# A graph layer's edge sort: parts of 14, 64 and 22 batches instead of 16, 64 and 20

## The chip, the cores and the metric

The kernel runs on one core of a Trainium2 chip. The metric is the time of one execution on the device in microseconds (us). Engines: PE is TensorE's matmul (PEld its weight load), DVE is VectorE, ACT is ScalarE, POOL is GpSimd, SP is SyncE, which here only issues DMAs. DMAs that SP issues go on queue q1, those of ACT on q10, those of POOL on q0.

## The reference

There are 3125 nodes and 103,125 edges, each edge with a row of 32 floats and with a node number `src`, in no order. The rows are reduced per node, and a small network runs over the result:

```
seg_sum = segment_sum(edge_attr, src)          # 3125 x 32
seg_max = segment_max(edge_attr, src)          # 3125 x 32, 0 where the node has no edge
seg_mean = seg_sum / max(count, 1)
h = relu(concat([seg_sum, seg_max, seg_mean, u], 1) @ W1 + b1)
out = layernorm(x + h @ W2 + b2)               # 3125 x 64
```

## The kernel before

The edges are sorted by node with a counting sort, and the sorted rows are then scanned. 128 edges are a tile, 8 tiles a batch, 10 batches a group; there are 100 batches (0 to 99), and a rest of 6 tiles that counts as batch 100. The batches are split into three parts, `PARTS = [16, 64, 20]`, and each part is sorted into a DRAM tensor of its own, so that the first parts can be scanned while the last is still being sorted. `FIRST` holds the first batch of each part (0, 16, 80, 100).

**Count.** For each batch of a part DVE writes one-hot rows of the node numbers (L849, L853) and PE sums them (L654). In part 0 the low half of the one-hots comes from POOL (`lo_off`, L434) and ACT (L550, L554) instead. From the sums comes the table where each node's run starts (L972 to L978). Nothing of a part can be placed before its table is there. The 64 batches of part 1 are counted while the batches of part 0 are placed, four or five per batch, as `AHEAD` says.

**Place.** For each batch PE, ACT and DVE work out the place in the sorted order of each of its 1024 edges. DVE's last step is L899, which writes `place`, a ring of 10 batches. It waits until batch b-10 is out of the ring (`scattered` is at least b-9).

**Scatter.** POOL issues one indirect DMA (L447) per tile, 806 in all, which writes 128 rows of 128 bytes from `rows` to `sorted_d`. Before the DMAs of batch b its sequencer waits for the places (L461), at the first batch of each half of a group for the rows themselves (L463, `rows_in`, two halves of five batches), and counts the batch as begun (L464). After the DMAs of batch b its sequencer waits for those of batch b-2 to land and adds one to `scattered` (L454), so that `scattered` reaches n when the DMAs of batch n+1 have been handed over and batch n-1 has landed. For the document, *T80* is the moment at which `scattered` reaches 80, and *T78* that at which it reaches 78. Groups of POOL's plan that stand alone (`("scatter", 0, 1)`) are written out, the others are loops.

**SP's queue.** SP issues, strictly in the order of its program, the loads of `rows` (`load_rows(g)`: two halves of 640 KB, each once the same half of group g-1 has been scattered) and the loads of sorted chunks for the scan (`load_chunk(s, c)`: 2 MB, the first of a part once the whole part is scattered; every chunk once the buffer is free, which for the third and fourth chunk of part 1 is after the first and second have been scanned).

**Scan, mend, fetch.** DVE scans each chunk (64 scans, L1111 and L1113), ACT writes it to `scanned_d` (L604), the carries between partitions are worked out (`carry`), POOL fetches the rows to mend (L480), and then fetches by indirect DMA each node's last row in each part (L489, 75 in all). The network and the norm follow, piece by piece, behind the last 25 fetches.

The order of the steps on PE, ACT and DVE is written by hand in `PLAN` (numbers of `place` are pairs of batches), that of POOL in `POOL_PLAN`.

Of the kernel before, what the change touches and what calls it, by code (L numbers as in the profile page):

```python
# [41 lines left out]
GB = 10  # L42
# [8 lines left out]
RT = REST_T + (TAIL > 0)  # L51
TILES = MAIN + RT
PAD = P * RT - REST
PARTS = [16, 64, 20]
NP_ = len(PARTS)
SLOT = BT + 1
NODE_P = 125
# [8 lines left out]

FIRST = [sum(PARTS[:s]) for s in range(NP_ + 1)]
assert FIRST[-1] == N_BATCH and all(b % 2 == 0 for b in FIRST)
KEPT = FIRST[1]
AHEAD = [FIRST[1] + (FIRST[2] - FIRST[1]) * max(b - 1, 0) // (KEPT - 1) for b in range(KEPT + 1)]  # L70
LATE = 2
M = [PARTS[s] * BT + (RT if s == NP_ - 1 else 0) for s in range(NP_)]
CHUNKS = []
for _m in M:
# [16 lines left out]

PLAN = [("count", 0), ("place", 0, 8), ("count", 1), ("load", 0), ("place", 8, 12), ("heads", 0), ("place", 12, 15),
        ("scan", 0, 0), ("place", 15, 16), ("carry", 0), ("place", 16, 20),
        ("load", 1), ("place", 20, 25), ("mend", 0), ("place", 25, 33), ("count", 2), ("place", 33, 36), ("heads", 1),
        ("place", 36, 40), ("place", 40, 45),
        ("scan", 1, 0), ("place", 45, 46), ("scan", 1, 1), ("place", 46, 47), ("scan", 1, 2), ("place", 47, 48),
        ("scan", 1, 3), ("carry", 1), ("load", 2),
        ("place", 48, 50), ("rest",), ("heads", 2), ("residual",), ("mend", 1), ("scan", 2, 0), ("scan", 2, 1), ("carry", 2),  # L100
# [1 line left out]
EARLY_J = 20  # L102


POOL_PLAN = [("scatter", 0, 1), ("scatter", 1, 2), ("scatter", 2, 4), ("mend", 0), ("scatter", 4, 6), ("scatter", 6, 8),
             ("scatter", 8, 10), ("rest",), ("mend", 1), ("fetch", 0, 0, 1), ("landed",), ("fetch", 0, 1, NODE_J),
             ("fetch", 1, 0, EARLY_J), ("mend", 2), ("fetch", 1, EARLY_J, NODE_J), ("fetch", 2, 0, NODE_J)]

# [4 lines left out]
for _s, _c in enumerate(CHUNKS):  # L113
    assert [p[2] for p in PLAN if p[:2] == ("scan", _s)] == list(range(len(_c)))


def gnn_kernel(nc, x, src, edges, u, w1, b1, w2, b2, out):
# [8 lines left out]
    with ExitStack() as ctx:  # L126
        def sb(name, shape, dt=F32):
            return ctx.enter_context(nc.sbuf_tensor(name, shape, dt))
# [45 lines left out]
        place = sb("place", [P, GB, BT], U32)  # L174
# [153 lines left out]
        def batches(s):  # L328

            return FIRST[s], FIRST[s + 1], s == NP_ - 1  # L330
# [17 lines left out]
        @block.sync  # L348
        def _(sp):
            key_main = src[0:P * MAIN].rearrange("(p t) -> p t", p=P)  # L350
            sp.dma_start(key_i[:, 0:EARLY], key_main[:, 0:EARLY]).then_inc(key_first, 16)
            sp.dma_start(key_i[:, EARLY:MAIN], key_main[:, EARLY:MAIN]).then_inc(key_loaded, 16)
            sp.dma_start(key_i[:, MAIN:MAIN + REST_T],
                         src[P * MAIN:N_EDGES - TAIL].rearrange("(p t) -> p t", p=P)).then_inc(key_loaded, 16)
            sp.wait_ge(made, 1)
            sp.dma_start(key_i[0:TAIL, TILES - 1:TILES],
                         src[N_EDGES - TAIL:N_EDGES].rearrange("(p t) -> p t", t=1)).then_inc(key_tail, 16)

            edge_main = edges[0:P * MAIN, :].rearrange("(p t) f -> p (t f)", p=P)

            def load_rows(g):

                for h in range(2):
                    if not (isinstance(g, int) and g == 0):
                        sp.wait_ge(scattered, g * GB - GB + HALF * h + HALF)
                    n = HALF * BT * FE
                    sp.dma_start(rows[:, HALF * h:HALF * h + HALF, :, :].rearrange("p a b c -> p (a b c)"),
                                 edge_main[:, bass.ds(g * (2 * n) + h * n, n)]).then_inc(rows_in[h], 16)

            load_rows(0)  # L370

            sp.dma_start(w1_s[:, :], w1[0:3 * FE, :]).then_inc(w_loaded, 16)
            sp.dma_start(w1_u[:, :], w1[3 * FE:3 * FE + 1, :]).then_inc(w_loaded, 16)
            sp.dma_start(u_s[:, :], u[0:1, :]).then_inc(w_loaded, 16)
            sp.dma_start(b1_s[:, :], b1.rearrange("(p a) -> p a", a=1)).then_inc(w_loaded, 16)
            sp.dma_start(w2_s[:, :], w2).then_inc(w_loaded, 16)
            sp.dma_start(b2_s[:, :], b2.rearrange("(a n) -> a n", a=1)).then_inc(w_loaded, 16)
            sp.dma_start(x_s[:, :, :].rearrange("p a b -> p (a b)"),
                         x.rearrange("(p j) f -> p (j f)", p=NODE_P)).then_inc(x_loaded, 16)

            def load_chunk(s, c):

                k = FIRST_CHUNK[s] + c
                if c == 0:
                    sp.wait_ge(scattered, batches(s)[1] + (s == NP_ - 1))
                    if s == NP_ - 1:
                        sp.wait_ge(pad_out, 16)
                if k >= 2:
                    sp.wait_ge(scanned, k - 1)
                a, b = CHUNKS[s][c]  # L390
                sp.dma_start(xs[:, k % 2, 0:b - a, :].rearrange("p a b -> p (a b)"),
                             sorted_d[s].rearrange("(p m) f -> p (m f)", p=P)[:, a * FE:b * FE]).then_inc(xs_in[k % 2], 16)

            for s in range(NP_):
                g0, g1 = FIRST[s] // GB, FIRST[s + 1] // GB
                lo_g = 1 if s == 0 else g0 + 1
                hi_g = min(g1 + 1, N_GROUPS)
                if hi_g > lo_g:  # L400
                    with sp.Fori(lo_g, hi_g) as g:
                        load_rows(g)
                if s == NP_ - 1:

                    sp.wait_ge(scattered, N_BATCH - GB + 1)
                    sp.dma_start(rows[:, 0, 0:REST_T, :].rearrange("p a b -> p (a b)"),
                                 edges[P * MAIN:N_EDGES - TAIL, :].rearrange("(p t) f -> p (t f)", p=P)).then_inc(rest_in, 16)
                    sp.dma_start(rows[0:TAIL, 0, REST_T, :], edges[N_EDGES - TAIL:N_EDGES, :]).then_inc(rest_in, 16)
                if s == 0:
                    sp.wait_ge(const_ready, 2)  # L410
                    for k in range(NP_):
                        sp.dma_start(scanned_d[k][P * M[k]:P * M[k] + 1, :], blank[:, :]).then_inc(blank_out, 16)
                for c in range(len(CHUNKS[s])):
                    load_chunk(s, c)


            for k, (a, b) in enumerate(blocks):
                sp.wait_ge(o_ready, k + 1)
                sp.dma_start(out.rearrange("(p j) f -> p j f", p=NODE_P)[:, a:b, :], o_s[:, a:b, :]).then_inc(out_done, 16)
            sp.wait_ge(out_done, 16 * NB)  # L420
# [3 lines left out]
        def _(pool):  # L424
# [59 lines left out]
            def fetch_nodes(s, j0, j1):  # L484
                if j0 == 0:
                    pool.wait_ge(mend_out, 16 * (s + 1))
                    pool.wait_ge(blank_out, 16 * NP_)
                for j in range(j0, j1):
                    pool.indirect_dma_start(  # L489
                        out=got[:, s - 1, j, :] if s else feat[:, j, 0:FR], out_offset=None, in_=scanned_d[s],  # L490
                        in_offset=bass.IndirectOffsetOnAxis(ap=at_n[:, s, j:j + 1], axis=0)).then_inc(
                            fetch_last[[j < b for _, b in blocks].index(True)] if s == NP_ - 1 else fetch_in[s][j >= EARLY_J], 16)

            for step in POOL_PLAN:
                if step[0] == "scatter":
# [23 lines left out]
        def _(act):  # L519
# [46 lines left out]

            for step in PLAN:
                if step[0] == "count":
# [77 lines left out]
        def _(pe):  # L646
# [55 lines left out]
            rings = carries = tables = 0  # L702
            for step in PLAN:
                if step[0] == "count":
# [138 lines left out]
        def _(dve):  # L843
# [107 lines left out]
            rings = 0  # L951
            for step in PLAN:
                if step[0] == "count":
# [287 lines left out]
```

## Time and profile before

| | |
|---|---|
| median of 3 runs | 1173.69 us (1172.6 to 1173.74) |
| the profiled execution | 1171.49 us |
| its span in the trace | 1169.7 us |
| POOL busy | 874.7 us (75%) |
| DVE busy | 738.6 us (63%) |
| PE busy | 591.0 us (51%) |
| ACT busy | 386.2 us (33%) |

The span runs from the first to the last instruction of the trace; 1.8 us of the execution's own time lie around it. Busy time leaves out the 0.30 us that POOL needs between two DMAs, so a POOL that issues without a pause shows 7 tenths. Times within the trace are counted from the span's start.

### The profile page before, as it was taken

What the parts mean: (1) busy time and instruction counts of PE and PEld (TensorE: products, weight loads), DVE (VectorE), ACT (ScalarE), POOL (GpSimd) and SP (SyncE); (2) the same over time, 40 slices, a digit from 0 to 9 for tenths busy, and PEclk for the clock granted to TensorE, in tenths of its full rate; (3) what the DMA queues carried; (4) which work ended last, traced back from release to release, by engine and by line L of the source; (5) the groups of instructions that cost most, each with busy time, mean ns of one, the idle gap of its engine ahead of it and who ended that gap; (6) DMA issues with size and microseconds to landing.
All of it is one profiled execution on the core that took longest, in us unless ns stands there. A gap on an engine that the chain in (4) does not pass through costs nothing.

```text
span 1169.7 us, 19548 instructions
## 1 busy us (share of the span) xinstructions
PE 591.0 (51%) x5869; PEld 504.8 (43%) x5869; DVE 738.6 (63%) x1923; ACT 386.2 (33%) x1883; POOL 874.7 (75%) x909
## 2 busy tenths in 40 slices
PE   7899976544754444444437747644413321610036
PEld 6788875443744333444336616534302220500014
DVE  8999977788634443334449657444349999753913
ACT  6444445333643333333321605433302220500003
POOL 4777777777777777777777777777777777777774
PEclk9999999965555555555555555555555555555568
DMA  2010102014010101011010101101045553203511
GB/s 92 14 37 14 37 15 98 23 35 177 17 36 13 35 13 38 16 32 35 13 35 14 35 13 35 36 13 35 13 179 229 222 188 124 71 13 116 212 27 46
DMA packets 37431, 71.62 MB, mean 61 GB/s; under 512 B 17287, under 2 KB 31520, under 8 KB 35714
## 3 DMA queue, kind: packets, MB, share of 16 engines
q1 hardware_dynamic: 6226, 28.50, 7.1%
q0 software_dynamic: 28288, 15.81, 6.0%
q10 hardware_dynamic: 2864, 26.67, 5.8%
q8 instruction: 25, 0.41, 0.1%
q14 instruction: 28, 0.23, 0.1%
HBM read 30.33 MB, written 40.59 MB: 61 GB/s over the span
## 4 chain that ended last, share of the span: by engine, by line
POOL 67%; issue 23%; DMA 4%; DVE 3%; PE 2%; POOLq 1%; ACT 0%; DVEq 0%
POOL sorted L447 64%; POOL got L489 3%; DMA sorted<-rows,place 2%; DVE rs L1111 1%; DVE rs L1113 1%; PE misc_p L654 1%; DMA xs<-sorted 1%; DMA got<-scanned,at_n 0%; DMA scanned<-rs 0%; POOLq L461 0%; POOL mended L480 0%; POOLq L464 0%; POOLq L454 0%; POOLq L126 0%; POOLq L453 0%
## 5 line engine op out<-in xcount | busy, mean ns | idle before, releaser
L447 POOL DMA_INDIRECT sorted<-rows,place x806 | 788.5, 978 | 255.8 <-issue 244.5
L541 ACT ACTIVATE rank_of<-match 128x128 bf16<-128x128 f32 x806 | 209.6, 291 | 332.4 <-PE match L689 217.7
L698 PE MATMUL entry_p<-part,hot_t 95*128 95x33 bf16 x806 | 112.6, 242 | 277.3 <-DVE part L885 277.2
L688 PE MATMUL match<-hot_t 128*128 128x128 bf16 x806 | 175.9, 304 | 97.6 <-ACT hot_t L530 97.6
L698 PEld LDWEIGHTS entry_p<-part,hot_t 95*128 95x128 bf16 x806 | 96.4, 125 | 292.5 <-DVE part L885 291.9
L541 ACT ACTIVATION_READ_ACCUMULATOR rank_of<-match 128x1 f32 x806 | 180.0, 223 | 0.0
L689 PE MATMUL match<-before,ident_b 128*128 128x128 bf16 x806 | 177.9, 307 | 0.0
L899 DVE TENSOR_TENSOR place<-base,rank 128x8 f32 (+2 forms) x101 | 17.5, 173 | 244.0 <-POOLq L454 201.0
L688 PEld LDWEIGHTS match<-hot_t 128*128 128x128 bf16 x806 | 112.0, 141 | 120.6 <-issue 109.6
L525 ACT COPY steps<-steps_p 95x264 f32<-95x264 f32 (+1 forms) x101 | 37.9, 376 | 260.3 <-PE steps_p L667 260.3
L530 ACT COPY hot_t<-hot_tp 128x1024 bf16<-128x1024 bf16 (+1 forms) x101 | 102.0, 1010 | 47.4 <-PE hot_tp L673 47.4
L689 PEld LDWEIGHTS match<-before,ident_b 128*128 128x128 bf16 x806 | 114.8, 142 | 0.3 <-issue 0.3
L699 PE MATMUL entry_p<-part,hot_t 95*128 95x33 bf16 x806 | 113.4, 243 | 0.0
L699 PEld LDWEIGHTS entry_p<-part,hot_t 95*128 95x128 bf16 x806 | 99.7, 127 | 0.0
L673 PE MATMUL hot_tp<-ident_b,hot 128*128 128x128 bf16 x678 | 88.0, 310 | 0.0
L879 DVE TENSOR_TENSOR_SCAN runs<-const_p,steps 95x297 f32<-95x297 f32 x101 | 78.0, 772 | 3.5
L849 DVE TENSOR_TENSOR hot_c<-const_p,hi_b 128x760 bf16<-128x760 f32 (+1 forms) x85 | 79.8, 939 | 0.3 <-issue 0.3
L849 DVE TENSOR_TENSOR hot<-const_p,hi_b 128x760 bf16<-128x760 f32 (+1 forms) x85 | 79.8, 938 | 0.0
L654 PE MATMUL misc_p<-hot_c 128*95 128x33 bf16 x678 | 67.1, 247 | 18.3 <-DVE hot_c L853 17.5
L654 PEld LDWEIGHTS misc_p<-hot_c 128*95 128x95 bf16 x678 | 60.6, 191 | 27.8 <-DVE hot_c L853 20.0
L673 PEld LDWEIGHTS hot_tp<-ident_b,hot 128*128 128x128 bf16 x678 | 72.2, 150 | 0.0
L667 PE MATMUL steps_p<-hot 128*95 128x33 bf16 x678 | 71.5, 273 | 1.1
(173 smaller groups left out, 921.4 us busy)
## 6 DMA issues: line engine op xcount, KB each, us to landing
scanned<-rs ACTq DMA_DIRECT2D x5, 4096.0 KB, 16.5
sorted<-rows,place POOLq DMA_INDIRECT x806, 2.1
rows<-in_edge_attr SPq DMA_DIRECT2D x20, 640.0 KB
xs<-sorted SPq DMA_DIRECT2D x5, 2048.0 KB, 13.8
scanned<-rs ACTq DMA_DIRECT2D x1, 4288.0 KB, 12.8
xs<-sorted SPq DMA_DIRECT2D x1, 2144.0 KB, 8.4
scanned<-rs ACTq DMA_DIRECT2D x1, 1024.0 KB
got<-scanned,at_n POOLq DMA_INDIRECT x50, 2.4
```

The lines of the kernel that those rows point to most:

```text
L447: pool.indirect_dma_start(out=sorted_d[s], out_offset=bass.IndirectOffsetOnAxis(ap=place[0:n, slot, t:t + 1], axis=0), in_=rows[0:n, slot, ...
L530: nc.scalar.copy(hot_t[:, par, 0:nt, :].rearrange("p a b -> p (a b)"), hot_tp[:, 0:nt * P]).then_inc(hot_t_ready, 1)
L541: ins = nc.scalar.activation(rank_of[:, par, t, :], match[h][:, (t % (BT // 2)) * P:(t % (BT // 2) + 1) * P], ACT.Relu, accum_out=rank[:, ...
L654: ins = nc.tensor.matmul(misc_p[0:HI, 0:LO], one_hot[:, t, 0:HI], one_hot[:, t, HI:P], start=first and t == 0, stop=final and t == nt - 1)
L667: ins = nc.tensor.matmul(by_tile[:, :, t], one_hot[:, t, 0:HI], one_hot[:, t, HI:P], start=True, stop=True)
L673: ins = nc.tensor.transpose(hot_tp[:, t * P:(t + 1) * P], one_hot[:, t, :], ident_b[:, :])
L688: nc.tensor.matmul(o, hot_t[:, par, t, :], hot_t[:, par, t, :], start=True, stop=False)
L689: ins = nc.tensor.matmul(o, ident_b[:, :], before[:, :], start=False, stop=True)
L698: nc.tensor.matmul(o, hot_t[0:HI, par, t, :], part1[0:HI, par, :, t], start=True, stop=False)
L699: ins = nc.tensor.matmul(o, hot_t[0:HI, par, t, :], part2[0:HI, par, :, t], start=False, stop=True)
L849: ins = v.tensor_tensor(dst[:, 0:nt, 0:HI], ramp_p.unsqueeze(1).to_broadcast([P, nt, HI]), hi_b[:, bass.ds(c, nt)].unsqueeze(2).to_broadca ...
L879: v.tensor_tensor_scan(flat(runs), keep_p[0:HI, :], flat(steps), 0.0, ALU.mult, ALU.add).then_inc(dve_step, 1)
```

## The change

Part 0 loses two batches, part 2 gains two. So the parts no longer end where a group or half a group ends: the new `FIRST` is 0, 14, 78, 100, and groups 1 and 7 (batches 70 to 79) each hold batches of two parts. `PLAN` is moved accordingly, group 7 is taken out of POOL's loop (a loop's DMAs all write one part's tensor), and SP's order around the end of part 1 changes: group 8's rows are now loaded between the second and the third chunk of part 1, no longer ahead of the first.

```diff
-PARTS = [16, 64, 20]
+PARTS = [14, 64, 22]
...
-PLAN = [("count", 0), ("place", 0, 8), ("count", 1), ("load", 0), ("place", 8, 12), ("heads", 0), ("place", 12, 15),
+PLAN = [("count", 0), ("place", 0, 7), ("count", 1), ("load", 0), ("place", 7, 12), ("heads", 0), ("place", 12, 15),
...
-        ("load", 1), ("place", 20, 25), ("mend", 0), ("place", 25, 33), ("count", 2), ("place", 33, 36), ("heads", 1),
-        ("place", 36, 40), ("place", 40, 45),
+        ("load", 1), ("place", 20, 25), ("mend", 0), ("place", 25, 32), ("count", 2), ("place", 32, 35), ("heads", 1),
+        ("place", 35, 39), ("place", 39, 45),
...
-POOL_PLAN = [("scatter", 0, 1), ("scatter", 1, 2), ("scatter", 2, 4), ("mend", 0), ("scatter", 4, 6), ("scatter", 6, 8),
+POOL_PLAN = [("scatter", 0, 1), ("scatter", 1, 2), ("scatter", 2, 4), ("mend", 0), ("scatter", 4, 6), ("scatter", 6, 7), ("scatter", 7, 8),
...
                 hi_g = min(g1 + 1, N_GROUPS)
+                if s == NP_ - 1:
+                    lo_g += 1
...
                 for c in range(len(CHUNKS[s])):
+                    if s == NP_ - 2 and c == 2:
+                        load_rows(FIRST[NP_ - 1] // GB + 1)
                     load_chunk(s, c)
```

SP's program from the loop over the rows of groups 2 to 8 to the end of part 1's chunks, before (two loads of rows in the loop, then four chunks of part 1, then group 9's rows):

```order
L367 DMA rows<-in_edge_attr 128x1280
L401 REGISTER_ALU
L401 COMPARE_AND_BRANCH
L391 DMA xs<-sorted 128x4096 x4
L401 UNCONDITIONAL_BRANCH
L367 DMA rows<-in_edge_attr 128x1280 x2
```

The same place in the changed program, where the loop covers groups 2 to 7 only:

```order
L367 DMA rows<-in_edge_attr 128x1280
L403 REGISTER_ALU
L403 COMPARE_AND_BRANCH
L391 DMA xs<-sorted 128x4096 x2
L367 DMA rows<-in_edge_attr 128x1280 x2
L391 DMA xs<-sorted 128x4096 x2
L403 UNCONDITIONAL_BRANCH
L367 DMA rows<-in_edge_attr 128x1280 x2
```

The rows of group 8 have moved behind two chunks of 2 MB, and those two now wait for `scattered` 78 instead of 80.

On DVE, the start of the program up to part 0's table, before (`rs` holds the kept one-hots of part 0, `incl` and `hist` are steps to the table):

```order
L849 TENSOR_TENSOR rs<-const_p,hi_b 128x8x95 x16
L968 TENSOR_SCALAR const_p<-slot_i 128x297
L972 SCALAR_TENSOR_TENSOR incl<-ones_lo,misc_p 95x33
L973 COPY hist<-misc_p 95x33
L976 SCALAR_TENSOR_TENSOR starts<-incl,misc_p,hist 95x33
```

and of the change:

```order
L853 TENSOR_TENSOR rs<-const_p,hi_b 128x8x95 x14
L972 TENSOR_SCALAR const_p<-slot_i 128x297
L976 SCALAR_TENSOR_TENSOR incl<-ones_lo,misc_p 95x33
L977 COPY hist<-misc_p 95x33
L980 SCALAR_TENSOR_TENSOR starts<-incl,misc_p,hist 95x33
```

Two one-hots less stand ahead of the first table; the steps behind are the same.

On POOL, the head of the loop over groups 6 and 7 before, behind the branch that closes the loop of groups 4 and 5:

```order
L501 COMPARE_AND_BRANCH
L501 UNCONDITIONAL_BRANCH
L501 ISA
L463 ISA
L447 DMA sorted<-rows,place 65536x32 x8
L453 ISA
```

and the scatters of the changed program behind the loop of groups 4 and 5, with groups 6 and 7 written out, and the head of the loop over groups 8 and 9:

```order
L505 COMPARE_AND_BRANCH
L451 DMA sorted<-rows,place 65536x32 x144
L451 DMA sorted<-rows,place 23296x32 x16
L505 UNCONDITIONAL_BRANCH
L505 ISA
L467 ISA
L451 DMA sorted<-rows,place 23296x32 x8
```

The number of scatters is the same, 806; 160 of them are no longer in a loop.

## Rows read from the trace of the kernel before

**Rows 1.** The page: shares of the chain that ended last.

```profile
POOL 67%; issue 23%; DMA 4%; DVE 3%; PE 2%; POOLq 1%; ACT 0%; DVEq 0%
```

**Rows 2.** Groups by line: POOL's scatters, count, busy, mean, idle ahead.

```profile
L447 POOL DMA_INDIRECT sorted<-rows,place x806 | 788.5, 978 | 255.8 <-issue 244.5 <-DVE place L899 10.4 <-DMA sorted<-rows,place 0.9
```

**Rows 3.** POOL in order of time (start, us): first scatter, batches 60, 70, 80, 96, 100.

```profile
26.96 1.14 POOL L447 DMA_INDIRECT sorted<-rows,place  x1 [10.38 <-DVE place L899]
...
644.00 0.97 POOL L447 DMA_INDIRECT sorted<-rows,place  x1 [0.30 <-issue]
...
747.57 0.96 POOL L447 DMA_INDIRECT sorted<-rows,place  x1 [0.30 <-issue]
...
849.47 0.97 POOL L447 DMA_INDIRECT sorted<-rows,place  x1 [0.30 <-issue]
...
1012.92 0.97 POOL L447 DMA_INDIRECT sorted<-rows,place  x1 [0.30 <-issue]
...
1054.72 0.97 POOL L447 DMA_INDIRECT sorted<-rows,place  x1 [0.30 <-issue]
```

**Rows 4.** DVE in order of time: part 0's one-hots, its table, batch 0's places.

```profile
4.04 13.79 DVE L849 TENSOR_TENSOR rs<-const_p,hi_b 128x760 bf16<-128x760 f32 x16
...
19.38 0.22 DVE L972 TENSOR_TENSOR_SCAN incl<-ones_lo,misc_p 95x33 f32<-95x33 f32 x1 [1.17 <-PE misc_p L654]
...
25.88 0.17 DVE L899 TENSOR_TENSOR place<-base,rank 128x8 uint32<-128x8 f32 x1
```

**Rows 5.** POOL: the last of 16 low halves.

```profile
15.96 0.63 POOL L434 TENSOR_TENSOR lo_off<-ramp_b,lo_b 128x264 bf16<-128x264 bf16 x1 [0.21 <-ACT lo_sq L550]
```

**Rows 6.** DVE: places of batches 3, 4 and 5.

```profile
49.94 0.17 DVE L899 TENSOR_TENSOR place<-base,rank 128x8 uint32<-128x8 f32 x1
...
57.65 0.17 DVE L899 TENSOR_TENSOR place<-base,rank 128x8 uint32<-128x8 f32 x1
...
66.55 0.17 DVE L899 TENSOR_TENSOR place<-base,rank 128x8 uint32<-128x8 f32 x1
```

**Rows 7.** The chain at T78 and at T80: steps of POOL's sequencer (POOLq).

```profile
833.82 0.03 POOLq L454
...
834.20 0.04 POOLq L463
...
854.27 0.02 POOLq L454
```

**Rows 8.** SP at T80: group 8's second half, then two chunks.

```profile
854.45 0.33 SPq L367 DMA_DIRECT2D rows<-in_edge_attr  x1
854.99 0.81 SPq L391 DMA_DIRECT2D xs<-sorted  x2
```

**Rows 9.** DMA issues, window 850 to 870 (median us to landing), and q1 from 868 to 869.

```profile
xs<-sorted SPq DMA_DIRECT2D x2, 2048.0 KB, 11.5
...
q1 hardware_dynamic: 5, 0.02, 4.0%
```

**Rows 10.** DVE: the first scan of part 1, and the places of batch 96.

```profile
864.15 0.42 DVE L1111 TENSOR_TENSOR_SCAN rs<-misc_p,xs 128x128 f32<-128x128 f32 x1 [9.54 <-DMA xs<-sorted]
...
996.78 0.17 DVE L899 TENSOR_TENSOR place<-base,rank 128x8 uint32<-128x8 f32 x1
```

**Rows 11.** Landing times of the seven chunk loads.

```profile
DMA to landing us min/median/max: 7.8/9.4/19.3
```

**Rows 12.** The tail: last part's first scan, ACT's writes, DVE's carry, third mend.

```profile
1071.96 0.44 DVE rs L1111
...
1093.60 11.77 ACTq L604 DMA_DIRECT2D scanned<-rs  x2
...
1110.16 0.23 DVE L1141 COPY carry<-misc_p 128x64 f32<-128x64 f32 x1 [0.46 <-PE misc_p L794]
...
1120.28 0.95 POOL L480 DMA_INDIRECT mended<-scanned,mend_at  x1 [0.30 <-issue]
...
scanned<-rs ACTq DMA_DIRECT2D x1, 4288.0 KB, 12.8
```

## The prediction

> **What bounds the kernel now.** First the page's chain: POOL's work and the "issue" time between its DMAs hold 90% of the span [rows 1]. Then POOL's row in the groups: 806 scatters of 978 ns, and of the 255.8 us that stand ahead of them 244.5 are the 0.30 us that POOL spends between any two; it waited once, 10.38 us for the first places, and 0.9 us in all after that [rows 2]. Then POOL in order of time: from the first scatter at 26.96 to batch 100 at 1054.72 it issues one scatter per 1.27 us (0.97 + 0.30), a batch per 10.17 us or little more, without a hole [rows 3]. Behind the last scatter come 75 fetches and 3 mends at nearly the same pace; the third mend at 1120.28 starts 0.30 us after what was ahead of it, so it waited for nothing visible [rows 12]. So three things can move the time: when the first scatter starts, a hole in POOL's row, and the pace. PE, ACT and DVE count only where they are late for POOL, and PE's clock is no term of the sum.
>
> The reader must see a second thing: POOL has two clocks. Its sequencer runs ahead of its DMAs. At 833.82 the sequencer adds the 78th to `scattered`, and at 834.20 it passes batch 80's wait for rows (L463); the first scatter of batch 80 starts at 849.47 [rows 7, 3]. So 849.47 - 833.82 = 15.65 us of handed-over work, 12 scatters of 1.27 us, lie between T78 and the scatter that could be late. A sequencer that is held for less than that leaves no hole.
>
> **The start.** Part 0's table needs 14 batches instead of 16. DVE's 16 one-hots take 13.79 us, 0.862 each [rows 4]; the low halves on POOL and ACT come every 0.63 + 0.21 = 0.84 us [rows 5]. Both streams end together just ahead of the table at 19.38, so two batches less give the smaller of 1.72 and 1.68: **-1.7 us**. The table, the places of batch 0 and the 0.9 us from their end (26.05) to the first scatter stay as they are.
>
> **The denser counting.** Part 1's 64 batches are now counted within 13 placed batches instead of 15: four after the first, then five for each. A batch of DVE with four counts takes 57.65 - 49.94 = 7.71 us, one with five 66.55 - 57.65 = 8.90 [rows 6]. POOL needs 10.17. So DVE still gains 1.3 us on POOL with every batch, if less than before, and the cost is **0**; without that cover each count more would cost 1.2 us a batch. The later steps of `PLAN` (second table, heads, first scan, third count) keep their distance from each other or come one pair earlier. Two more batches in the third count cost DVE 2 x 1.2 = 2.4 us; POOL's row shows no wait for places behind batch 0 [rows 2], and where DVE is latest, at batch 96, its places still come 1012.92 - 996.95 = 16 us ahead of the scatter [rows 10, 3]: **0**. Without that cover the 2.4 us would be paid in full.
>
> **The hole at batch 80.** This is where SP's order bites. Before, group 8's first half was asked for at `scattered` 75 and lay ready. Now it stands behind two chunks of 2 MB, and these wait for T78. At just that moment POOL's sequencer comes to batch 80 and needs that half. So the sequencer is held for as long as 2 x 2048 KB and then 640 KB take on queue q1. Before there was a moment with exactly this load in another order: at T80, SP issues 640 KB at 854.45 and the two chunks at 854.99 and some 0.4 later [rows 8]. The first chunk had landed when DVE's scan started at 864.15 [rows 10], 9.1 us after its issue; the median of the two, which is their mean, is 11.5, so the second took 13.9 and had landed at 855.4 + 13.9 = 869.3, and the queue's last five packets do fall between 868 and 869 [rows 9]. All three loads together took 869.3 - 854.45 = 14.9 us. A queue that works its loads off in turn has landed the last of them equally late in either order; I take that. Now: T78 is 833.82, SP issues from 834.0 (0.18 behind the sequencer's step, as 854.45 - 854.27 was [rows 7, 8]), the rows land at 848.9, and an idle POOL starts 0.9 us after it is let go (26.05 to 26.96): 849.8. The backlog would have made it 849.47. The hole is **+0.3 us**, estimated; it is a difference of two numbers near 15, so its bounds are wide: 0 where the rows land a little sooner, and where they land as late as the slowest chunk of the trace, 19.3 us [rows 11], it is 0.2 + 19.3 + 0.9 - 15.65 = 4.7 us. That slowest one shared the engines with a 4 MB write from ACT; at T78 none is under way, so I take the low end.
>
> What is late next: `scattered` 79 and 80 come when POOL has taken batches 80 and 81. The queue is empty then, so 8 scatters are handed over at once and T80 follows some 4 us behind the rows, at about 20 us after T78, as now. DVE's ring notices little. The first scan of part 1 even starts 9.5 us sooner after T80, since its chunk was asked for at T78 and DVE waited 9.54 us for it [rows 10]. That is worth nothing by itself, but everything behind it on DVE and SP is that much earlier for POOL: batch 96's places, which come just when the sequencer wants them, 15 to 16 us ahead of their scatter, get air; so do group 9's rows, which wait behind the fourth chunk.
>
> **The written-out groups.** Groups 6 and 7 (160 scatters) were one loop, passed twice. Group 6 took 747.57 - 644.00 = 103.57 us, group 7, the second pass, 101.90; groups 8 and 9 together took 205.25, as the two did (205.47) [rows 3]. If the first pass is dear because its instructions are new, group 7 now pays the difference of 1.7 us as well. If group 6 was slow because it was a loop's, it can gain at most down to the pace of 10 x 10.17 = 101.7: 1.9 us. I take **+0.3 us**, near the middle, a little up because the difference does follow first and second pass.
>
> **The tail.** The last chunk has 48 columns instead of 32. ACT's two writes follow the two last scans: 1093.60 and 1105.04. So 32 columns took 11.4 us for 64 scans, 0.178 each, against 0.338 for 134 (the scans of the chunk ahead ran from 1071.96 to 1093.60): 1.6 ns a column, 16 x 64 x 1.6 ns = 1.6 us. The carry is ready at 1110.4, and the last write, 1 MB, begins at 1105.04; the 4.3 MB ahead of it took 12.8 us, so 1.5 MB should take under 5 and be there at 1112 [rows 12]. The mend starts at 1120.28, so the backlog hides a sequencer that is let go before 1119.4: 7 to 9 us of air are left of 9 to 11. **0**; from then on each us of scan would cost a us.
>
> **Sum.** -1.7 + 0 + 0.3 + 0.3 + 0 = -1.1 us. The profiled execution of 1171.49 (span 1169.7 and 1.8 around it) would be 1170.4. It lies 2.2 below the median of the runs; on that median I forecast 1173.69 - 1.1 = **1172.6 us**. This is less than 0.2% (2.3 us), which is about what a measurement of this kernel can tell from no change.
>
> The backlog also has a rule. The Trainium skill (Advanced Engine Details and Errata, "Engine Queue Depths") gives GpSimd a queue of 8 instructions. By that rule the cover at batch 80 would be 8 x 1.27 = 10.2 us and the hole 15.1 + 0.9 - 10.2 = 5.8 us, the sum +4.4; this trace shows 12 scatters between the sequencer and the DMA, not 8, and by that row the hole is 0.3.
>
> **Rivals.**
> - *The backlog does not cover a real stop* (0.10). The longest hold that this trace shows without a hole is a few us. If only the eight scatters of batch 79 run on while the sequencer stands (the rest of the lead being something that vanishes when it stops), the hole is 15.1 + 0.9 - 8 x 1.27 = 5.8 us and the time 1173.7 - 1.7 + 5.8 + 0.3 = **1178.1: slower**. For it: no long stop is in the trace. Against: 15.65 us between T78 and 849.47 at an unbroken pace. The change turns slower than before once the cover is under 14.6 us, and visibly so under 12.3.
> - *The rows land late* (0.10): the three loads share the engines with up to 12 scatters, and need 17 to 19.3 us instead of 15. Hole 2.4 to 4.7: 1174.7 to **1177.0**. Against: in the same spot at T80 scatters went on too.
> - *No hole, and no price for code* (0.15): the rows land ahead of 848, the start gives 1.7, and group 6 gains half of its 1.9: 1173.7 - 1.7 - 0.9 = **1171.1**, faster.
> - *The start gives nothing* (0.05), because the first scatter waits for something else, such as its rows: 1173.7 + 0.6 = **1174.3**, not faster. Against: 10.38 us of POOL's wait are put down to DVE's places.
> - The forecast itself (0.60), own range 1171.6 to 1173.9.
>
> **How the numbers follow.** Slower by over 0.2% are the first two rivals nearly whole, but not the low end of the second: 0.17. Faster by over 0.2% is the end of the third only: 0.15. The rest, 0.68, is within. The range leaves out the end of the first rival and the best of the third: 1170.8 to 1177.0.
>
> **What the new profile would show.** The first scatter at 25.3. Places of batches 3 to 13 every 8.9 us. POOL's sequencer held at batch 80 for about 15 us, and its scatter row unbroken, or with a gap of up to 1 us. DVE's first scan of part 1 with no wait for its chunk. The third mend without a wait. A gap of 3 us or more ahead of the first scatter of batch 80 would make the prediction wrong, as would a first scatter later than 26, or any other gap in POOL's row.

## The result and the profile after

The changed kernel took 1169.34 us (median of 12 runs, 1168.01 to 1171.91), the kernel before 1173.72 in as many runs on the same chip (1170.55 to 1176.29). The ratio is 0.9969, with a 95% interval of 0.9957 to 0.998: 3.6 us or 0.3% faster. (The ratio is not that of the two medians, which differ by 4.4 us; gains are given by the ratio from here on.) The forecast was 1172.6 with a range from 1170.8 to 1177.0, so it was wrong: in the size of the gain, and in giving "within 0.2%" the most.

Line numbers of the changed kernel are 4 higher (the scatter is L451, the cast L887, the places L903). Its group row has no more idle time than [rows 2]; beside "issue" nearly all of it is the 10.37 us for the first places:

```profile
L451 POOL DMA_INDIRECT sorted<-rows,place x806 | 788.0, 978 | 255.8 <-issue 243.9 <-DVE place L903 11.3 <-DMA rows<-in_edge_attr 0.3
```

The shares of the chain. POOL and issue have less than in [rows 1], since this chain goes through DVE's counting in the first batches instead of POOL's row beside it, which has no pause either:

```profile
POOL 54%; issue 19%; DVE 17%; PE 6%; DMA 2%; ACT 1%; POOLq 1%; DVEq 0%; SPq 0%
```

POOL in order of time (start, us): first scatter, the scatters around the one that the rows could have held, batch 100, third mend, last fetch. They answer to [rows 3, 12].

```profile
25.24 1.14 POOL L451 DMA_INDIRECT sorted<-rows,place  x1 [10.37 <-DVE place L903]
...
843.67 0.96 POOL L451 DMA_INDIRECT sorted<-rows,place  x1 [0.30 <-issue]
844.94 0.97 POOL L451 DMA_INDIRECT sorted<-rows,place  x1 [0.30 <-DMA rows<-in_edge_attr]
846.22 0.97 POOL L451 DMA_INDIRECT sorted<-rows,place  x1 [0.30 <-issue]
847.49 0.96 POOL L451 DMA_INDIRECT sorted<-rows,place  x1 [0.30 <-issue]
...
1052.54 0.97 POOL L451 DMA_INDIRECT sorted<-rows,place  x1 [0.30 <-issue]
...
1118.13 0.95 POOL L484 DMA_INDIRECT mended<-scanned,mend_at  x1 [0.30 <-issue]
...
1156.21 0.98 POOL L493 DMA_INDIRECT got<-scanned,at_n  x1 [0.30 <-issue]
```

The first scatter is 1.72 us earlier than the 26.96 of [rows 3], and no pause stands at batch 80, whose first scatter is the one at 846.22. The same place in the chain, with SP's issues and the rows of group 8 (short pieces of "issue" between them are left out):

```profile
830.68 0.03 POOLq L458
830.72 0.33 SPq L391
831.11 0.43 SPq L391
831.58 13.17 DMA rows<-in_edge_attr
844.77 0.02 POOLq L468
844.79 0.16 issue
```

T78 was at 830.68, and the rows had landed at 844.75. So POOL's sequencer stood for 14 us, and behind it the scatters went on. DVE's first scan of part 1 no longer waits 9.54 us for its chunk, as in [rows 10]:

```profile
853.62 0.43 DVE L1115 TENSOR_TENSOR_SCAN rs<-misc_p,xs 128x128 f32<-128x128 f32 x1 [0.18 <-issue]
```

**Where the rest came from.** A start 1.7 us earlier does not make 3.6. Between any two scatters 1.271 us pass, mostly; some pitches are longer. In the traces I took for each kernel, I added up what the pitches over 1.32 us ("long pitches") had above 1.271, from the first scatter to batch 100's:

| trace | first scatter | to batch 100 | long pitches | their excess | way without it |
|---|---|---|---|---|---|
| before, shown | 26.96 | 1027.76 | 61 | 10.47 | 1017.29 |
| before, again | 26.96 | 1029.15 | 63 | 11.87 | 1017.28 |
| before, written out | 26.95 | 1028.56 | 60 | 11.18 | 1017.38 |
| after, shown | 25.24 | 1027.30 | 51 | 10.05 | 1017.25 |
| after, again | 25.23 | 1026.37 | 44 | 9.18 | 1017.19 |
| after, rows first | 25.24 | 1026.36 | 46 | 8.96 | 1017.40 |

The way without the excess is the same within 0.2 us in all six. So what differs between the kernels, beside the start, is how often and how long a scatter is held: 1.8 us less on the mean of three traces each. One long pitch in each trace only holds the first mend (1.29 us over). The rest of the excess is no wait that the profile names: it lies inside the scatter's own length. What is at work beside nearly all of these scatters is one of a few lines of DVE. DVE and POOL in order of time, in the dense counting of the kernel before (start, length, us):

```profile
103.28 0.32 DVE L883 CAST part<-runs 95x297 bf16<-95x297 f32 x1
103.38 1.05 POOL L447 DMA_INDIRECT sorted<-rows,place  x1 [0.30 <-issue]
103.63 0.47 DVE L885 TENSOR_TENSOR part<-runs,part 95x297 bf16<-95x297 f32 x1
...
110.99 0.31 DVE L883 CAST part<-runs 95x297 bf16<-95x297 f32 x1
111.09 1.05 POOL L447 DMA_INDIRECT sorted<-rows,place  x1 [0.30 <-issue]
111.33 0.47 DVE L885 TENSOR_TENSOR part<-runs,part 95x297 bf16<-95x297 f32 x1
```

and of the changed one:

```profile
99.81 0.31 DVE L887 CAST part<-runs 95x297 bf16<-95x297 f32 x1
100.00 0.97 POOL L451 DMA_INDIRECT sorted<-rows,place  x1 [0.30 <-issue]
100.16 0.46 DVE L889 TENSOR_TENSOR part<-runs,part 95x297 bf16<-95x297 f32 x1
101.27 0.97 POOL L451 DMA_INDIRECT sorted<-rows,place  x1 [0.30 <-issue]
```

Before, a scatter starts 0.10 us into DVE's cast and lasts 1.05 us instead of 0.97; 7.71 us later the same happens again. After, it starts 0.19 us into the cast and lasts 0.97. In batches 1 to 15 of the kernel before, 12 scatters met the cast in this way (11 in each of the other two traces), in the changed one 1 (in all three). The subtraction behind it is met 1 and 3 times there.

Over all casts of the trace of the kernel before the rule is narrow. A scatter that starts x us after the cast, with x from 0.05 to 0.17, is held 0.18 - x (0.05: 0.13; 0.08: 0.10; 0.12: 0.06; 0.17: 0.01), one that starts later, or no more than 0.03 us after it, is not. At the subtraction (0.47 us, two SBUF inputs) it is 0.34 - x (0.08: 0.26; 0.16: 0.18), 23 times with 4.4 us; at the cast 26 times with 2.4 us. (In the other two traces of the kernel before 26 and 24 times with 5.2 and 4.7 us, and 25 and 24 times with 2.3 and 2.2.)

That the cast is met at 0.10 us each time is no accident. Six scatters take 7.626 us, DVE's batch 7.71; so DVE comes 0.08 us later in POOL's step each time, and the scatter that is held slips by those same 0.08 us and meets DVE at the same point again. With five counts DVE takes 8.90 us, and seven scatters 8.897: there is nothing to slip, and the scatter stays where it started, clear of the cast. The Trainium skill (SBUF — State Buffer, "Who interferes with whom") has DVE and GpSimd share one pair of SBUF ports: a cast may run in a mode that takes the pair, an instruction with two SBUF inputs takes the shared read port, and one with a single input outside that mode takes neither. By that rule a cast can hold a scatter, and so can an instruction with two SBUF inputs; the experiments below bear on both.

### The profile page after: what moved, and what is told of

Read it like the earlier page. It is cut to its first block, busy times and chain, and to the rows that moved or that the text cites. A ratio compares the mean times of both kernels' runs of the same rounds, so it can differ in the third digit from the quotient of the medians.

```text
span 1167.5 us, 19541 instructions
## 1 busy us (share of the span) xinstructions
PE 588.2 (50%) x5869; PEld 503.2 (43%) x5869; DVE 740.6 (63%) x1929; ACT 385.5 (33%) x1879; POOL 873.1 (75%) x907
## 4 chain that ended last, share of the span: by engine, by line
POOL 54%; issue 19%; DVE 17%; PE 6%; DMA 2%; ACT 1%; POOLq 1%; DVEq 0%; SPq 0%
POOL sorted L451 51%; DVE hot_c L853 4%; DVE rs L1117 3%; DVE rs L1115 3%; POOL got L493 3%; PE entry_p L702 1%; PE misc_p L658 1%; DVE hot_c L857 1%; DVE runs L883 1%; DMA rows<-in_edge_attr 1%; PE entry_p L703 1%; DMA xs<-sorted 1%; DVE base L898 1%; DVE picked L895 1%; DVE part L889 1%
## 5 line engine op out<-in xcount | busy, mean ns | idle before, releaser
L451 POOL DMA_INDIRECT sorted<-rows,place x806 | 788.0, 978 | 255.8 <-issue 243.9
L903 DVE TENSOR_TENSOR place<-base,rank 128x8 f32 (+2 forms) x101 | 17.3, 171 | 244.2 <-POOLq L458 226.7
## 6 DMA issues: line engine op xcount, KB each, us to landing
scanned<-rs ACTq DMA_DIRECT2D x1, 3584.0 KB, 11.3
```

What stands on the lines that cost most here:

```text
L451: pool.indirect_dma_start(out=sorted_d[s], out_offset=bass.IndirectOffsetOnAxis(ap=place[0:n, slot, t:t + 1], axis=0), in_=rows[0:n, slot, ...
```

## The experiments

Theories: (A) the gain beside the start is fewer scatters held by DVE's instructions on the shared port; (B) it is the written-out groups; (C) the order on SP gives or costs something at batch 80; (D) it is chance. Each ratio is to the kernel before, timed beside it on the same chip.

**The two kernels once more, and the order of the rows.** The first two are unedited (they test D).

> The kernel before, unaltered, timed against itself. Both theories: ratio 1.000 within its interval; first scatter at 27.0. What it tells: how far two sets of runs of one kernel differ, and how much the way from the first scatter to batch 100 (1027.8 us in the trace at hand) varies from trace to trace. If it varies by 1 us or more, a difference of 2 us in the median beyond the start's 1.7 can be noise; if it is the same to 0.3 us, it can not.

> The changed kernel once more, unaltered, for a second trace and more times. Theory (the start gives 1.7 us, there is no hole at batch 80, the rest is scatter to scatter noise of POOL's pace): ratio to the kernel before 0.9980 to 0.9985 (-1.7 to -2.3 us), first scatter at 25.2, batch 80 without a gap, and the way from the first scatter to batch 100 within 1 us of 1027.5. Rival (the change also makes POOL's row faster by 1 to 3 us, somewhere between the first scatter and the last): ratio 0.996 to 0.9975, and in the trace less than 1026 us from the first scatter to batch 100.

Measured: before 1173.23 us, 1.0005 (0.9991 to 1.0019); changed 1170.17, 0.9972 (0.9958 to 0.9987). The gain is there again, 3.3 us: D is out for the gain as a whole. In `rows_first` the changed kernel asks for the first half of group 8's rows ahead of part 1's first chunk, as before:

```diff
...
+                    if s == NP_ - 2 and c == 0:
+                        load_rows(FIRST[NP_ - 1] // GB + 1, (0,))
                     if s == NP_ - 2 and c == 2:
-                        load_rows(FIRST[NP_ - 1] // GB + 1)
+                        load_rows(FIRST[NP_ - 1] // GB + 1, (1,))
```

> The changed kernel, but the first half of group 8's rows is asked for ahead of part 1's first chunk, so that POOL's sequencer is not held at batch 80. Theory (a hold of 14 us is covered by 15.4 us of handed-over scatters): same time as the changed kernel within 0.3 us, ratio to the kernel before as of the changed kernel, no gap at batch 80 in either. Rival (the hold costs something in some executions): 0.5 to 3 us faster than the changed kernel.

Measured: 1170.41, 0.9971 (0.9956 to 0.9985), the same as the changed kernel. The hold of the sequencer costs nothing, and the new order gains nothing either: C is out.

**The written-out groups alone**, on the kernel before:

```diff
-POOL_PLAN = [("scatter", 0, 1), ("scatter", 1, 2), ("scatter", 2, 4), ("mend", 0), ("scatter", 4, 6), ("scatter", 6, 8),
+POOL_PLAN = [("scatter", 0, 1), ("scatter", 1, 2), ("scatter", 2, 4), ("mend", 0), ("scatter", 4, 6), ("scatter", 6, 7), ("scatter", 7, 8),
```

> The kernel before with nothing changed but groups 6 and 7 of the scatters written out and no longer a loop. Theory of the prediction (a first pass is dearer): +0.3 us, at most +1.7, ratio 1.000 to 1.0015. Rival (a loop's scatters are slower, and this is where the changed kernel gained what the start does not explain): -0.5 to -2 us, ratio 0.998 to 0.9995, with groups 6 and 7 together under 204.8 us in the trace (205.5 before).

Measured: 1172.88, 0.9997 (0.9982 to 1.0011). So the code term is between -2.1 and +1.3 us. The interval alone does not exclude a small gain; the trace does: groups 6 and 7 took 205.18 us against 205.47 and 205.65 in the two traces of the kernel before, where the rival wanted less than 204.8. At most some 0.4 us is left for B, and it is out as the source of the 2 us that the start leaves open.

**How far the backlog reaches.** The changed kernel with 2.9 MB that nobody reads loaded ahead of group 8's rows (`got` and `feat` are overwritten later):

```diff
                     if s == NP_ - 2 and c == 2:
+                        for e in range(EXTRA):
...
+                            sp.dma_start(dst, edge_main[:, 0:w]).then_inc(extra_in, 16)
                         load_rows(FIRST[NP_ - 1] // GB + 1)
...
+                if s == 0 and j0 == 0:
+                    pool.wait_ge(extra_in, 16 * EXTRA)
```

> The changed kernel with 2.9 MB of loads that nobody uses set on SP's queue between part 1's second chunk and group 8's rows (same results). In the changed kernel 4.85 MB land 13.9 us after the first issue, of which the flow itself takes about 12.4, 0.39 MB per us; 2.9 MB more make 7.3 us. Theory (the cover is what lies between T78 and batch 80's first scatter, 15.4 us, and a hold beyond it costs in full): the rows land 21.2 us after the first issue, a hole of 6 to 6.5 us ahead of batch 80's first scatter and nowhere else, ratio to the changed kernel 1.005, to the kernel before about 1.002 to 1.003. Rival (handed-over scatters are not the cover; POOL has other slack, such as its later waits): hole or not, the end moves by less than 3 us. Rival (the queue covers only 8 scatters): hole over 10 us.

Measured: 1177.01, 1.002 (1.0009 to 1.0031). POOL around the one gap:

```profile
845.44 0.97 POOL L457 DMA_INDIRECT sorted<-rows,place  x1 [0.30 <-issue]
846.71 0.97 POOL L457 DMA_INDIRECT sorted<-rows,place  x1 [0.31 <-issue]
854.29 0.97 POOL L457 DMA_INDIRECT sorted<-rows,place  x1 [6.60 <-DMA rows<-in_edge_attr]
```

The gap is 7.58 - 1.27 = 6.3 us, between the 6 and 6.5 expected. The scatters that were handed over run on while the sequencer stands for a long time, and what is over their cover is paid in full. So the prediction's first rival, that the backlog does not cover a real stop, is out.

**Two batches more moved.** `PARTS = [12, 64, 24]`, with the plan shifted in the same way:

```diff
-PARTS = [14, 64, 22]
+PARTS = [12, 64, 24]
...
-PLAN = [("count", 0), ("place", 0, 7), ("count", 1), ("load", 0), ("place", 7, 12), ("heads", 0), ("place", 12, 15),
+PLAN = [("count", 0), ("place", 0, 6), ("count", 1), ("load", 0), ("place", 6, 12), ("heads", 0), ("place", 12, 15),
...
```

> One step further the same way: parts of 12, 64 and 24 batches. Theory: the first scatter comes another 1.7 us sooner, at 23.5. Six counts per placed batch make DVE's step 10.1 us, just under POOL's 10.17, so DVE stays only some 5 us ahead of POOL in the first twelve batches and does not fall behind. At batch 80 the chunks are asked for at T76, 20 us sooner, so POOL's sequencer is not held. The last chunk has 64 columns, 1.6 us more of scan, covered ahead of the third mend. Ratio to the kernel before 0.995 to 0.9965, that is 1.5 to 2 us under the changed kernel. Rival (DVE falls behind in the dense counting, PE or ACT being slower than the sum of DVE's steps): gaps ahead of batches 5 to 14 and no gain, ratio 0.997 or more. Collisions of DVE's cast and subtraction with POOL's scatters could add or take 1 us.

Measured: 1169.98 (before 1174.95), 0.9956 (0.9939 to 0.9973). The first scatter is at 23.52, once more 1.72 us earlier; behind batch 0 the places never came less than 1.9 us ahead of their scatter.

**DVE a little slower.** The kernel before with a small memset in each of the batches 1 to 15:

```diff
...
                             for a in ahead[1:]:
                                 count_batch(a, a % 2, 1)
+                            if b:
+                                v.memset(nudge[:, :], 0.0)
```

> The kernel before, with one small memset (128x64) more on DVE behind each of the batches 1 to 15, nothing else. It changes the period of DVE in the dense stage from 7.71 us, which is 6.06 of POOL's scatters of 1.271, to about 7.8. Theory (a scatter that starts 0.05 to 0.12 us after DVE's fast cast L883 is held until the cast is over, 0.18 us after its start, and the period decides how often the two meet; 11 of the 12 long scatters of the first 100 us of the kernel before are of this kind, and only 3 of the changed kernel): the hits move; with 7.8/1.271 = 6.14 the phase walks through instead of standing, so 2 to 5 hits in place of 9 from batch 1 to 15, 0.3 to 0.6 us off POOL's row there, too little for the median. Rival (the long scatters have to do with the loads or with code, not with the phase): the same 9 long scatters.

Measured: 1174.71, 0.9998 (0.9985 to 1.0011), and 11 scatters were held at the cast in batches 1 to 15 as before. The expectation failed. The memset made DVE's batch 7.73 us (casts at 103.43 and 111.16) and the hold 0.10 instead of 0.08: it grew to exactly 7.73 - 7.63. This is what showed that POOL is dragged along, and that a small shift can't free it.

**DVE slower by a whole pair of one-hots**, the kernel before again:

```diff
...
                             for a in ahead[1:]:
                                 count_batch(a, a % 2, 1)
+                            if b:
+                                one_hots(spare[:, :, :], b * BT, BT)
```

> The kernel before, and DVE makes one more pair of one-hots that nobody reads in each of the batches 1 to 15; the result is unchanged. DVE then takes about 8.9 us a batch there instead of 7.71, as the changed kernel's DVE does, and 18 us more in all. Theory (the number of held scatters hangs on how DVE's period stands to seven or six scatters of 1.271 us): the holds at the cast in batches 1 to 15 fall from 11 or 12 to at most 4, and the way from batch 1 to batch 16 from 153.8 to 154.0 us to 153.0 to 153.4. Behind batch 15 all is as in before, so the whole gains under 1 us: ratio 0.999 (0.998 to 1.0005). Rival, that the saving came from something else in the change (the parts' sizes, the order on SP): the holds stay at 11 and the way at 153.8, ratio 1.000. Rival, that DVE's lead is too small for this: gaps in POOL's row and up to 3 us more, ratio 1.002.

Measured: 1172.82 (before 1173.62), 0.9991 (0.9982 to 1.0). Of the 12 holds at the cast in batches 1 to 15 one is left, and the way from batch 1 to batch 16 is 152.86 us instead of 153.77. DVE's batch became 8.91 us, and 10.16 (eight scatters) where it has five counts. DVE's cast, then POOL, 0.20 us apart:

```profile
114.23 0.32 DVE L884 CAST part<-runs 95x297 bf16<-95x297 f32 x1
114.43 0.97 POOL L448 DMA_INDIRECT sorted<-rows,place  x1 [0.31 <-issue]
114.58 0.47 DVE L886 TENSOR_TENSOR part<-runs,part 95x297 bf16<-95x297 f32 x1
```

About 18 us of useless work on DVE, and this stretch became 0.9 us shorter. The whole kernel's interval reaches 1.0, so that it is faster in all is likely and not shown.

**Which instruction holds: two SBUF inputs.** The cast of the kernel before as a maximum of the tensor with itself (the same values):

```diff
-                v.tensor_copy(flat(part1), flat(runs)).then_inc(dve_step, 1)
+                v.tensor_tensor(flat(part1), flat(runs), flat(runs), ALU.max).then_inc(dve_step, 1)
```

> The kernel before with the cast L883 done as a maximum of the tensor with itself: the same values, but an operation with two inputs in SBUF and 0.47 us long in place of 0.32. Theory (what holds a scatter is a DVE operation that uses the SBUF port which POOL also needs, either a fast cast or an operation with two SBUF inputs like the subtraction L885 right behind it, whose hits cost 0.18 us each): more and dearer hits at this line, 25 hits of 0.09 become 25 to 60 of 0.1 to 0.2 us, POOL's row 1 to 6 us longer, ratio to the kernel before 1.001 to 1.005. Rival (only the fast cast does it): hits at this line vanish, POOL's row 2 us shorter, ratio 0.998.

Measured: 1179.7 (before 1174.95), 1.0035 (1.0023 to 1.0047). Scatters held at this line: 44, with 9.0 us, instead of 24 to 26 with 2.2 to 2.4. One of them:

```profile
104.81 0.47 DVE L883 TENSOR_TENSOR part<-runs 95x297 bf16<-95x297 f32 x1
104.92 1.19 POOL L447 DMA_INDIRECT sorted<-rows,place  x1 [0.30 <-issue]
```

**One SBUF input, the same length.** The three kernels with a reduction over one element:

```diff
-                v.tensor_copy(flat(part1), flat(runs)).then_inc(dve_step, 1)
+                v.tensor_reduce(flat(part1), flat(runs).unsqueeze(2), AX.X, ALU.max).then_inc(dve_step, 1)
```

> The kernel before, with DVE's cast of the scan (part 1 of the sum, 95x297) written as a maximum over one element: the same values, one SBUF input, and about the length that the cast with two SBUF inputs had (0.46 us instead of 0.31). The arithmetic is unchanged. Theory (a scatter is held where it meets a DVE instruction that works SBUF through the shared port): no scatter is held at this line any more (26 were in before, 2.4 us in all; 44 with 9.0 us in the kernel with two inputs, which has the same length), POOL's row from the first scatter to batch 100 shortens by about 2 us to about 1026, if the subtraction behind it is not met more often (22 to 26 times in the traces so far, 0.18 us each); the ratio is 0.998 (0.9965 to 0.9995). Rival A, that any long DVE instruction in that place holds a scatter, whatever its ports: as with two inputs, about 44 holds and a ratio of 1.003. Rival B, that the faster cast was not what held the scatters: holds at this line stay at about 25 and the ratio at 1.000.

> The changed kernel with the cast written as a maximum over one element (one SBUF input, 0.46 us). Theory: it gains only what holds it still had at this line, 12 or 13 times and 1.1 to 1.25 us, and so less than the kernel before gains from the same edit; ratio about 0.996 (0.9945 to 0.9975), 1 us under the changed kernel. The dense period becomes 9.05 us, no longer seven scatters, so the subtraction may be met more or less often than the 22 times of now, by 5 holds or 1 us either way. Rival, that the changed kernel's gain has nothing to do with the port: the same edit gains both kernels alike, or neither.

> Parts of 12, 64 and 24 batches with the cast written as a maximum over one element. Theory: 1 us under the kernel with these parts (ratio 0.9956), which is 0.9947 (0.993 to 0.9965), the fastest of all. Rival: DVE's lead in batches 2 to 13, which was 2.1 us at its least, is used up by 0.15 us more a batch (1.6 us in all), so that 0.5 us of lead is left and one late step opens a gap of up to 1 us; ratio 0.996.

Measured, with before at 1173.62: before 1171.84, 0.9986 (0.9975 to 0.9998); after 1168.86, 0.9956 (0.994 to 0.9973); parts 12, 64, 24: 1167.09, 0.9944 (0.9927 to 0.996), the fastest of all. At this line no scatter is held any more in any of the three, though DVE's instruction has the same length as the one with two inputs, that held 44. Where one starts beside it, in the kernel before:

```profile
112.80 0.46 DVE L883 TENSOR_REDUCE part<-runs 95x297 bf16<-95x297 f32 x1
113.29 0.47 DVE L885 TENSOR_TENSOR part<-runs,part 95x297 bf16<-95x297 f32 x1
113.40 1.20 POOL L447 DMA_INDIRECT sorted<-rows,place  x1 [0.30 <-issue]
```

The hold has gone over to the subtraction, which has two SBUF inputs: 33 times and 5.9 us in this trace, against 23 to 26 and 4.4 to 5.2; 15 of the 33 are in batches 1 to 15, where there were 1 to 3. DVE's batch is 7.85 us here, and the hold that comes with every batch is 7.85 - 7.63 = 0.23. That part of my expectation (the subtraction not met more often) failed, and yet its way from the first scatter to batch 100 is 1026.94 us, since 2.4 us at the cast are gone. `one_port_after` gains 1.5 to 1.9 us on the changed kernel by the ratios (1 was forecast), but the intervals overlap, and its trace, as that of `extra2`, had a pitch of 1.273 to 1.274 instead of 1.271 all through (2 us in 800 scatters), so only its long pitches can be compared: 43 with 8.80 us, against 44 to 51 with 9.0 to 10.1 in the changed kernel. In `one_port_p12` 34 long pitches with 6.17 us are left, and the way is 1023.21.

So the runs show which instructions hold a scatter: the short cast, the maximum and the subtraction with two SBUF inputs each, and not the reduction with one. That it is the ports that do it is the account of the Trainium skill named above; all three agree with it, and nothing here looks at a port itself.

All kernels in which DVE's dense stretch was altered show the one relation (the usual batch of that stretch, and the six, seven or eight scatters that are nearest below it; six are 7.63, seven 8.90, eight 10.17 us):

| kernel | DVE's batch | less 6, 7 or 8 scatters | held each time |
|---|---|---|---|
| before | 7.71 | 0.08 | 0.08 at the cast |
| small memset | 7.73 | 0.10 | 0.10 at the cast |
| two inputs | 7.86 | 0.23 | 0.23 at the cast's place |
| one input | 7.85 | 0.23 | 0.23 at the subtraction |
| after | 8.90 | 0.00 | nothing |
| one pair more | 8.91 | 0.01 | nothing |
| after, one input | 9.05 | 0.15 (0.13 with its pitch) | 0.13 or 0.14 at the subtraction |
| parts 12, 64, 24 | 10.09 to 10.18 | 0.01 at most | nothing |
| the same, one input | 10.27 | 0.10 | 0.10 at the subtraction |

With five counts in a batch (every fourth of the first two kernels) DVE takes 8.90, and there is no hold, or 0.03 at most. So for the counting stretch A is shown. It also says what `one_port_before` gave away: its stretch from batch 1 to 16 took 155.59 us, longer than the 153.77 of the kernel before, and it gained behind it.

## Why the prediction was wrong

- **The start: right.** -1.7 forecast, 26.96 - 25.24 = 1.72 measured, and 1.72 once more with 12 batches.
- **The denser counting: this is the step that failed.** I asked only whether DVE keeps ahead of POOL, found 8.90 under 10.17, and wrote **0**. The lead did hold; places came every 8.90 us. But DVE's batch also decides how often it meets a scatter. From batch 1 to batch 16 POOL took 153.77, 154.01 and 153.82 us with the old counting, and 153.22, 153.04 and 153.03 with the new one: -0.8. `slower_dve` brings that about with nothing else of the change.
- **The pace taken as a constant: the same failure further on.** My three things that can move the time had the pace among them; the sum then gave it no term. I read 10.17 us or little more for a batch and passed over the "little more", which is 10.5 us up to batch 100 in the trace at hand. Behind batch 16 the changed kernel's means of three traces are lower by 0.0 (to batch 40), 0.3 (to 60), 0.4 (to 78), 0.4 (to 100) and 0.5 (to the last fetch): 1.5 us. Up to batch 100 it is 1.1 us, nearly all of it holds again: at the subtraction 22 or 23 with 4.3 to 4.7 us before and 19 or 20 with 3.6 to 3.9 after, at the cast 12 or 13 with 1.2 to 1.3 before and 10 or 11 with 0.9 to 1.1 after. Why they are fewer in just these stretches stays open: single traces of one kernel differ there by as much, and no run isolates it. The 0.5 behind batch 100 is something else, the first fetches behind the third mend: two of them took 1.59 and 1.28 us in `before_again` (1.54 and 1.29 in `written_out`), and 1.16 and 0.95 in the other trace of the kernel before and in the three of the changed one. The kernel before shows both, and `p12` has the long ones (1.60 and 1.29), so this 0.5 is not shown to be the change's.
- **The hole at batch 80: +0.3 forecast, 0 measured.** The mechanism was right. The rows landed 14.1 us after T78 instead of 15.1, and the backlog covered 15.5 us (830.68 to 846.22), as it had covered 15.65 before. A GpSimd queue of 8, as the Trainium skill has it (Advanced Engine Details and Errata, "Engine Queue Depths"), would by estimate have made a hole of 844.75 + 0.9 - 830.68 - 8 x 1.27 = 4.8 us here; there is none, and the scatters between the sequencer's step and the one that waits were 12 again.
- **The written-out groups: +0.3 forecast, nothing measured** (0.9997, and no longer in the trace). That the first pass was 1.7 us longer in [rows 3] was holds too: 103.57 us for group 6 is 1.9 more than 80 x 1.271, and its long pitches make up all of that; the written-out group 6 took 103.35.
- **The tail: right.** The third mend waited for nothing.

The rival that came nearest, no hole and no price for code (1171.1, chance 0.15), was right on both of these; its 0.9 us from group 6 came from the wrong cause.

Put together: -1.7 from the start, -0.8 from the counting, -1.5 behind batch 16, is -4.0 up to the last fetch in the means of three traces. By the ratios of the whole times it is -3.6 (-2.3 to -5.0) and -3.3 (-1.5 to -4.9). What lies behind the last fetch differs more from trace to trace than the kernels do: 11.4, 14.9 and 12.3 us before, 11.3, 11.7 and 13.9 after. The start and the counting, 2.5 us, are shown by runs of their own; the rest is not.

## What to carry to other kernels

Where one engine issues DMAs without a pause and is the bound, its pitch is part of the sum: count the pitches that are longer than the usual one, and look at what the other engines start just ahead of them. An engine that runs in a steady beat beside it can lock on to it, and then each beat costs what its period has over a whole number of DMAs, until the period is changed by much, or the instruction for one that does not hold. That an engine has time to spare doesn't say that how it spends it is free.

## What the runs showed of the hardware

- A GpSimd indirect DMA that starts 0.05 to 0.17 us into DVE's cast (95x297, SBUF to SBUF, 0.31 us) ends its hold 0.18 us after the cast's start. With two SBUF inputs (0.47 us) that is 0.34 us after, and the hold up to 0.29 us. With a reduction of one input (0.46 us) 15 scatters started in the same 0.05 to 0.12 us and none was held (0.02 at most). The Trainium skill (SBUF — State Buffer, "Who interferes with whom") has an instruction with two SBUF inputs contend with a GpSimd instruction that reads SBUF, and infers from another case that it does not stall descriptor generation. For an indirect DMA, which reads `place`, the first was borne out and the second was not: 44 were held in one run, for 9.0 us, and the kernel was 0.35% slower.
- TensorE's clock is no term here: the trace of `nudge` was granted 0.994 of full speed in the mean (the upper level, 2.4 GHz, all through), that of the kernel before, again, 0.597 (the lower level, 1.2 GHz, for most of the span behind its first sixth), and the ways from the first scatter to batch 100 were 1029.16 and 1029.15 us.
